# State-space scan: the sum over the states as four 64x64 products in the four quarters of the array

**Profile.** One profiled execution on the slowest core, in us unless ns is written; L12 is line 12 of the kernel. 1 busy time (PEld: TensorE's weight loads), 2 busy tenths in 40 slices (PEclk: granted clock), 3 DMA queues, 4 the chain that ended last, 5 costly groups with the idle time before them and its releaser, 6 DMA issues. The chain is left out here.

```text
span 2353.6 us, 29666 instructions
## 1 busy us (share of the span) xinstructions
PE 1489.0 (63%) x7216; PEld 1084.2 (46%) x7217; DVE 1313.9 (56%) x2551; ACT 865.8 (37%) x1704; POOL 874.7 (37%) x747
## 2 busy tenths in 40 slices
PE   3599930798174777667765305926049928588994
PEld 2488730698031222222223304915049915477993
DVE  5499950232967999999997701366013376311334
ACT  2288720343145544554441202412013312333441
POOL 1000017455010666666662075500755510460552
PEclk7599955899585999999998557955579965799997
DMA  5000021221201000000000211231122220310224
GB/s 205 0 1 0 0 90 52 67 64 55 63 8 14 1 0 0 0 0 0 0 0 0 81 36 49 59 79 72 48 64 67 60 72 1 130 61 7 70 66 114
DMA packets 106416, 103.31 MB, mean 44 GB/s; under 512 B 16890, under 2 KB 93279, under 8 KB 105232
## 3 DMA queue, kind: packets, MB, share of 16 engines
q1 hardware_dynamic: 88944, 72.00, 10.5%
q0 software_dynamic: 17408, 30.60, 4.0%
HBM read 59.35 MB, written 47.62 MB: 45 GB/s over the span
## 5 line engine op out<-in xcount | busy, mean ns | idle before, releaser
L1291 POOL DMA_INDIRECT results<-ex_y,ex_x x288 | 292.7, 1016 | 337.8 <-DVE ex_y L1259 224.6
L869 POOL TENSOR_TENSOR xn_cm<-xn_cm,scan_c 128x1024 f32<-128x1024 f32 x128 | 301.2, 2353 | 195.7 <-DVE xn_cm L835 194.4
L773 PE MATMUL ps<-xn_cm,ident 128*128 128x512 f32 x448 | 244.1, 671 | 130.7 <-POOL xn_cm L869 103.8
L1143 ACT ACTIVATE ex_hid<-ps,ex_w_all 128x256 f32<-128x256 f32 x416 | 174.1, 471 | 414.9 <-PE ps L1087 414.1
L1284 POOL DMA_INDIRECT slots<-ex_row,ex_idx x256 | 252.1, 985 | 166.5 <-issue 101.1
L835 DVE TENSOR_TENSOR_SCAN xn_cm<-xn_tm,ps 128x1024 f32<-128x1024 f32 x128 | 292.6, 2286 | 5.8 <-ACT xn_tm L807 0.8
L1098 PEld LDWEIGHTS ps<-ex_w_all,ex_hid 128*128 128x128 f32 x2304 | 278.5, 192 | 6.5
L1098 PE MATMUL ps<-ex_w_all,ex_hid 128*128 x2304 | 280.5, 275 | 0.0
L1087 PE MATMUL ps<-ex_xT,ex_w 128*128 128x256 f32 x1152 | 278.6, 386 | 0.9 <-DVE ex_xT L1245 0.7
L1081 PE MATMUL ps<-ident,ex_x 128*128 128x128 f32 x304 | 59.4, 280 | 288.0 <-DMA ex_x<-slots 286.8
L1087 PEld LDWEIGHTS ps<-ex_xT,ex_w 128*128 128x128 f32 x1152 | 211.5, 194 | 25.6 <-DVE ex_xT L1245 1.9
(11 more groups left out here) (396 smaller groups left out, 1881.3 us busy)
## 6 DMA issues: line engine op xcount, KB each, us to landing
ex_x<-slots SPq DMA_DIRECT2D x152, 129.0 KB, 2.2
ex_row<-results SPq DMA_DIRECT2D x32, 512.0 KB, 7.1
ex_w_all<-in_L_experts SPq DMA_DIRECT2D x24, 578.0 KB, 8.0
slots<-fill SPq DMA_DIRECT2D x4, 1354.5 KB, 13.5
results<-ex_y,ex_x POOLq DMA_INDIRECT x288, 2.3
results<-fill SPq DMA_DIRECT2D x4, 1024.0 KB, 15.1
slots<-ex_row,ex_idx POOLq DMA_INDIRECT x256, 2.3
ex_w_all<-in_L_experts SPq DMA_DIRECT2D x8, 512.0 KB, 6.8
```

The costliest lines, as they stand in the source:

```text
L773: last = pe.matmul(y_ps[h], core.ident[:, :], hc[n % 2][:, h, :], start=n == 0, stop=n == NS - 1)
L869: pool.tensor_tensor(hc[u], h_st[u], over(c_sb[u][:, :], 1, HALVES), ALU.mult).then_inc(s["hc"], 1)
L1143: act.activation(hid[u % 2][:, f, :], h_ps[u % 2][:, f, :], act_fn, bias=of(e, B1 + f, B1 + f + 1) if bias else 0.0).then_inc(s["act"], 1)
L1291: pool.indirect_dma_start(core.results, bass.IndirectOffsetOnAxis(ap=xbuf[v][:, t, C:C + 1].bitcast(I32), axis=0), ybuf[v][:, t, :], None, ...
```

**Timings so far.**

- median of 3 runs: 2360.01 us (2356.75 to 2360.8)
- profiled execution, its own time: 2355.75 us
- its span in the profile: 2353.6 us
- granted TensorE clock, mean: 0.803 of full speed
- TensorE busy: 1489.0 us (63%)
- VectorE busy: 1313.9 us (56%)
- ScalarE busy: 865.8 us (37%)
- GpSimd busy: 874.7 us (37%)

**Computes.**

```python
def step(h, inp):
    dt_t, B_t, C_t, x_t = inp
    dA = jnp.exp(dt_t[..., None] * A)
    h = dA * h + (dt_t * x_t)[..., None] * B_t[:, None, :]
    y = jnp.einsum('bdn,bn->bd', h, C_t)
    return (h, y)
...
_, ys = jax.lax.scan(step, h0, scan_xs)
y = ys.transpose(1, 0, 2) + xc * D
y = y * jax.nn.silu(z)
```

**Modification.** The adding up of one state was two products with the 128x128 identity, one for each half of the channels. It becomes four products with a 64x64 block of the identity, one for each half of the channels and each half of the partitions. For the first half of the channels the rows 0 to 63 go to the output partitions 0 to 63 and the rows 64 to 127 to 64 to 127; for the second half they are swapped, so that the four products use the four different quarters of the array. The finish reads the second sum from the swapped partitions, and so works in four operations of 64 partitions where it had two of 128. Three waits of TensorE ahead of the adding up now also count up a semaphore (`wait_turn`).

```diff
+        Q = P // 2
...
+                def quarters(rows, start, stop):
+                    for h in range(HALVES):
+                        for q in range(2):
+                            r, o = q * Q, (q ^ h) * Q
+                            last = pe.matmul(y_ps[h][o:o + Q, :], core.ident[r:r + Q, r:r + Q], rows[r:r + Q, h, :],
+                                             start=start, stop=stop)
+                    last.then_inc(s["summed"], 1)
+
                 def add_up(c, n):
                     if n == 0 and c is not first:
-                        pe.wait_ge(s["y_read"], c)
-                    pe.wait_ge(s["hc"], c * NS + n + 1)
-                    for h in range(HALVES):
-                        last = pe.matmul(y_ps[h], core.ident[:, :], hc[n % 2][:, h, :], start=n == 0, stop=n == NS - 1)
-                    last.then_inc(s["summed"], 1)
+                        wait_turn(pe, s["y_read"], c, core.passed)
+                    if c is not first:
+                        wait_turn(pe, s["hc"], c * NS + n + 1, core.passed)
+                    else:
+                        pe.wait_ge(s["hc"], n + 1)
+                    quarters(hc[n % 2], n == 0, n == NS - 1)
 
                 def add_up_last(c, n):
-                    pe.wait_ge(s["hc"], c * NS + n - 1)
-                    for h in range(HALVES):
-                        last = pe.matmul(y_ps[h], core.ident[:, :], hc[n][:, h, :], start=False, stop=n == 1)
-                    last.then_inc(s["summed"], 1)
+                    if c is not NB:
+                        wait_turn(pe, s["hc"], c * NS + n - 1, core.passed)
+                    else:
+                        pe.wait_ge(s["hc"], NB * NS + n - 1)
+                    quarters(hc[n], False, n == 1)
...
                     dve.wait_ge(s["summed"], c * NS + NS)
                     for h in range(HALVES):
-                        x = m.xc[:, h, chunk(c)]
-                        dve.scalar_tensor_tensor(x, x, m.d[:, h:h + 1], y_ps[h], ALU.mult, ALU.add).then_inc(s["chain"], 1)
+                        for q in range(2):
+                            r, o = q * Q, (q ^ h) * Q
+                            x = m.xc[r:r + Q, h, chunk(c)]
+                            dve.scalar_tensor_tensor(x, x, m.d[r:r + Q, h:h + 1], y_ps[h][o:o + Q, :], ALU.mult, ALU.add)\
+                                .then_inc(s["chain"], 1)
                     dve.wait_ge(s["chain"], links)
...
-                            finish(c - 1, c * HALVES)
-                finish(NB - 1, NB * HALVES)
+                            finish(c - 1, c * HALVES * 2)
+                finish(NB - 1, NB * HALVES * 2)
```

**Predicted.** The prediction took VectorE to set the scan's pace, with TensorE having slack. Two extra additions of 0.69 us in each of eight finishes make 11.0 us, so 2360 + 11 gives 2371 us, range 2363 to 2405 us.

**After the run.** Run time stayed within half a per cent, up by 0.45%.

The changed kernel takes 2366.30 us (median of 9 runs, 2363.75 to 2368.01) against 2354.51 us for the kernel before, over nine runs of each: a ratio of 1.0045, 95% interval [1.0035, 1.0056], or 10.6 us more (8.2 to 13.2); the two medians lie 11.8 us apart. The nine runs before include the three that gave the 2360.01 us of the table; single runs of that kernel spread from 2352.5 to 2360.8 us. The span of the profiled execution is 2361.6 us against 2353.6.

What follows compares the result with a forecast made beforehand.

Steps and rivals of the forecast that it cites:

- VectorE's extra additions: In the scan's finishes on VectorE: four additions of 64x512 replace two of 128x512, 11.0 us more over eight finishes.
- An addition of half the partitions: VectorE's finish: an addition lasts by its columns, not its partitions, so one of 64x512 keeps its 0.69 us.
- Each extra addition adds 0.69 us: VectorE's finish: two more additions at 0.69 us each add 1.38 us to each of eight finishes.
- All of it is on the path, nothing is given back: Eight finishes on VectorE: all 11.0 us lengthen the kernel, with nothing returned but perhaps a microsecond at the last sum.
- The last sum gives back perhaps a microsecond: TensorE's last adding up in the scan: the change might return perhaps a microsecond there.
- A fall of the clock would cost the scan 10 to 30 us: TensorE in the scan: a lower granted clock lengthens every product and eats some states' slack, some 10 to 30 us more.
- a less busy TensorE may be granted less: TensorE's clock in the scan, 0.97 at 40 us of 60 busy, may fall if TensorE is less busy.
- The rival that the quarters run one after the other: TensorE's adding up doubles to about 3.7 us and bounds the scan, 82 us more; chance one in eight.

**Why the prediction was right, and where its terms were not.**

The changed kernel took 1.0045 times [1.0035, 1.0056] the time before, 10.6 us more where 11.0 had been forecast. The forecast of 2371 us stood on a median of 2360.01 us before; nine runs have 2354.51, and the changed kernel has 2366.30. The direction and the main cause were right. That the size was right as well is in part luck, as terms were wrong in ways that cancelled. By the profiles the additions cost 8 x 1.68 = 13.4 us where 11.0 were forecast, the gating products gave 5.7 us back where nothing was, the stretch ahead of the first finish gave 0.3, and the output projection behind the scan cost 2.3 us that no term of the forecast had: 9.7 us, beside the 9.6 read off directly.

**The main cause: VectorE's extra additions, shown.** VectorE sets the pace of the scan, and the finish of each chunk stands in its row of work. With the swapped sum the finish needs four additions of 64x512 instead of two of 128x512. With that split alone, TensorE unchanged, the kernel took 1.0035 times [1.0021, 1.0048] the time before, 8.2 us more, and with the crossed products alone only 2.6 us more. An addition of half the partitions does take as long as a whole one, 0.71 to 0.75 us, as forecast. The three waits of TensorE that the change rewrote cost nothing that the runs show: a kernel with them, but with uncrossed products and two additions, took the time of before.

**"Each extra addition adds 0.69 us": too small.** It added 0.84. Four additions take 3.06 us where two took 1.38. Of the two whole ones the second starts 0.64 us after the first, 0.08 us before that ends; of the four each starts 0.74 to 0.79 us after the one before, 0.03 us after that ended. With three additions (one of 128 partitions, then two of 64) the second, which starts at partition 0 like the first, came after 0.64 us, and the third, which starts at partition 64, after 0.76. So the longer spacing shows up wherever the start partition changes; there the one before also always covers 64 partitions, and no run tells the two apart.

**"All of it is on the path, nothing is given back": wrong, and the larger miss.** Seven of the eight finishes got back 0.82 us each. The gating product behind the additions took 2.05 us before, because it began while GpSimd was still multiplying a state by C; pushed 1.68 us later it finds GpSimd done and takes 1.23 us. The net for a finish inside the scan is 0.85 us, 62.89 us from finish to finish against 62.04, not 1.38. With three additions instead of four it was 62.15 us, so the third cost 0.11 us and the fourth the rest; and both with three additions and with the two of before the gating product ended 1.08 us after GpSimd's, although with three it began 0.8 us later. The trace so agrees with the Trainium skill, SBUF — State Buffer, "SBUF: two separate sides", by which VectorE with two SBUF inputs and GpSimd take a shared port pair in turn as an exclusive lock, and the later one waits in full. So the scan lost 7.3 us up to the last gating product in the profile, not 11.0.

**"The last sum gives back perhaps a microsecond": wrong.** VectorE waited 4.59 us for it after and 4.56 before. The quarters ran at half the clock and took 1.98 us for a state, as the whole products had.

**"A fall of the clock would cost the scan 10 to 30 us": the fall came, the cost did not, and it showed elsewhere.** The granted clock of a stretch of the scan fell from 0.97 to 0.50, that is from nearly always 2.4 GHz to 1.2 GHz. The four quarters overlap so well that eight passes at the lower level take 1.98 us, just what the four passes of before took at the higher one. The spreading products slowed from 0.39 to 0.61 us and TensorE's idle time before a state's sum shrank from 1.13 to 0.70 us, still above zero. With the crossed quarters but two additions of 128 partitions, the chunk took 62.05 us. What the lower clock did cost is the output projection behind the scan, which starts with it. With the crossed quarters alone VectorE waited 4.30 us for the first product instead of 2.57, and 2.7 us more in all; that kernel was 1.0011 times [1.0002, 1.0020] the time before, 2.6 us. In the changed kernel the first wait was 4.30 us too, and 2.3 us were lost in all. This loss has a second cause that overlaps with the first: with the clock high all through the scan, but the last finish alone 1.7 us longer, TensorE stood 4.89 us instead of 3.21 before the projection, the clock there was 0.57 for the first four microseconds instead of 1.00, and 1.6 us were lost as well. So the 8.2 us of the split alone and the 2.6 us of the crossed products alone can't simply be added, though their sum of 10.8 comes near the 10.6.

**Why the clock fell, shown as far as runs can.** With the second half's products on the same two quarters as the first half's, not crossed, the granted clock was 0.97, the adding up took 1.93 us, and the time was that of the kernel before (1.0007 [0.9997, 1.0017]). So it was the crossing, with its fourfold overlap, that let it fall, not the 64x64 products. TensorE was busy for 44.9 us of 60 at 0.50 in the changed kernel and for 38.9 of 60 at 0.97 without the crossing, so the busy time of the profile does not tell which clock an engine is granted; it also counts the same work longer at the lower clock (a state's four whole passes take 3.78 us there and 1.98 at the higher). The prediction had thought that a less busy TensorE may be granted less. At the full clock the crossed passes of a state would take about 1 us (an estimate, half of their 1.98), against 1.93 uncrossed, which is in line with that thought but argued, not shown. The Trainium skill, TensorE: Matmul & The Clock Gate, "What's actually happening", has the lower clock as the default and activity as what releases it; which of the two kernels has more activity in that sense no run here shows, so the trace neither bears this out nor speaks against it.

**The rival that the quarters run one after the other: refuted.** The prediction gave it one chance in eight, at 82 us. Eight passes one by one would have taken about 3.7 us at the full clock; they took 1.98 at half of it.

**A gain hidden in the change.** In the kernel with four additions and the old products VectorE waited 1.5 us in the scan for TensorE, 1.1 of them behind finishes: TensorE stands 5.5 us for a finish, restarts at half the clock (as it does in the kernel before, after 3.8 us) and then needs 3.6 to 3.8 us for a state's sum. The changed kernel's crossed quarters need 1.99 us there and VectorE never waits for the spread behind a finish. The quarters so take about 0.23 us off each finish to finish, 62.90 instead of 63.13 us, of a loss that the split itself brings.

What stays open: three additions took 6.8 us more in the runs and their profile shows 3.4. The fourth layer, which is the same in all kernels, takes 3 us less in some profiles than in others, so some of the totals may hold a shift that is not of the change; no run shows how much.

**What to carry to other kernels.**

Making an engine faster that has slack buys nothing; price what the new layout asks of the engine that sets the pace, and there an addition of 64 partitions cost as much as one of 128, and a little more where the start partition changed. Before adding up such costs, look for what the neighbour engine does at that moment: the gating product, begun 1.7 us later, took 1.23 us instead of 2.05, as GpSimd was done. And packing TensorE's work into less time can cost it the higher clock; here that was paid in the stage behind, with 2.7 us.

**What the runs showed of the hardware.**

- Four 64x64 products on the four quarters run at once: eight passes of 512 columns in 1.98 us at the lower clock, at which four whole-array passes took 3.78. On two quarters it is two at a time: eight passes in 1.93 us at the higher clock. In the crossed form four passes start within 0.06 us of each other and last 1.1 us, so the two row halves write into one PSUM bank, in different partition halves, at the same time. The Trainium skill, TensorEngine Tiling (Array Packing), "Gotcha 1: PSUM Pressure", has it that different row tiles cannot do that; the measured overlap differs, and the measurement decides for this form.
- The granted clock was 0.50 with TensorE busy for 44.9 of 60 us (four crossed quarters) and 0.97 with it busy for 38.9 of 60 (the same passes on two quarters).
- An addition that starts at another partition than the one before it started 0.74 to 0.79 us after it, one that starts at the same partition 0.64 us. In each of the longer cases the one before covered 64 partitions; which of the two makes the difference no run here tells.
